# A post-norm attention and mixture-of-experts layer: Q normalisation on another engine, a reordered expert stage, and stores issued by ScalarE

### Which function is being tuned?

```python
# attention, per head
qs = softmax(q); ks = softmax(k); gl = log_sigmoid(k) / 16
S = S * exp(g_t)[..., None] + k_t[..., None] * v_t[..., None, :]   # over time
o_gla = einsum('bhk,bhkv->bhv', q_t, S)
y = softmax(causal(rope(q) @ rope(k).T * D ** -0.5)) @ v
attn_out = (0.5 * y + 0.5 * o_gla) @ Wo
x = layernorm(x + attn_out)
# experts
probs = softmax(x @ gate_w.T); topk_p, topk_i = top_k(probs, 2)
eo = (silu(x @ w1[e].T) * (x @ w2[e].T)) @ w3[e].T                  # 8 experts, inner width 176
y = sum over the two chosen e of topk_p * eo
sh = (silu(x @ sw1.T) * (x @ sw2.T)) @ sw3.T                        # inner width 352
out = layernorm(x + y + sh)
```

### Which lines change?

- In the attention `Q_NORM` goes from one VectorE instruction over 128x1024 to eight ScalarE instructions over 128x128 with a scale for each row, and the steps stand in another order (`SLOTS`, `START`).
- `expert_plan()` is reordered. All of the second sequence's router (`X1`, `LOGITS`, `BACK`, `ROUTE`, `RANK`) and its `SCATTER` stand ahead of the first sequence's slots, no longer beside them. `RU 0` to `RU 3` stand ahead of `SCATTER 0`.
- All of `SU` has its low part on GpSimd; `RU 4` to `RU 7` have it on VectorE.
- The router picks the best two from the logits. The softmax weights come later, for both sequences at once (`WEIGH`, beside slot 6).
- The first normalisation is computed a sequence at a time, and the block 1 transpose (`TURN`) uses the `y` banks.
- SyncE asks for the down weights first and the second half of the up weights after them, and doesn't store the slots; ScalarE does, after it has copied the rows out of the bank.

```diff
-POOL_LOTS = 6
+POOL_LOTS = 4
-    plan = [("STAT",), ("DEV",), ("LN", 0), ("GATE",), ("X1", 0), ("LN", 1), ("X1", 1), ("LOGITS", 0), ("LOGITS", 1), ("BACK", 0), ("BACK", 1),
-            ("ROUTE", 0, 0), ("SU", 0), ("SU", 1), ("ROUTE", 0, 1), ("SU", 2), ("SD",), ("UP", 0, 0), ("ROUTE", 0, 2), ("UP", 0, 1), ("ORDER",), ("RANK", 0), ("ROUTE", 0, 3),
-            ("DOWN", 0, 0), ("SCATTER", 0), ("RU", 0), ("UP", 0, 2), ("DOWN", 0, 1), ("RU", 1), ("UP", 1, 0), ("DOWN", 0, 2), ("RU", 2), ("SHARED", 0),
...
-    plan += slots(0, {0: [("X1", 2)], 1: [("X1", 3)], 2: [("LOGITS", 2)], 3: [("LOGITS", 3), ("BACK", 2)], 4: [("BACK", 3), ("ROUTE", 1, 0)], 6: [("ROUTE", 1, 1)],
-                      8: [("ROUTE", 1, 2)], 9: [("RANK", 1)], 10: [("ROUTE", 1, 3), ("SCATTER", 1)]})
+    plan = [("STAT", 0), ("DEV", 0), ("LN", 0), ("GATE",), ("LN", 1), ("SU", 0), ("STAT", 1), ("DEV", 1), ("X1", 0), ("SU", 1), ("TURN", 1), ("LOGITS", 0), ("SU", 2),
+            ("LOGITS", 1), ("BACK", 0), ("SD",), ("BACK", 1), ("ROUTE", 0, 0), ("ORDER",), ("RU", 0), ("UP", 0, 0), ("RU", 1), ("RANK", 0), ("ROUTE", 0, 1), ("RU", 2), ("RU", 3),
+            ("UP", 0, 1), ("DOWN", 0, 0), ("SCATTER", 0), ("LN", 2), ("LN", 3), ("UP", 0, 2), ("DOWN", 0, 1), ("RU", 4), ("UP", 1, 0), ("RU", 5), ("DOWN", 0, 2),
+            ("SHARED", 0), ("RU", 6), ("UP", 1, 1), ("DOWN", 1, 0), ("RU", 7), ("RD", 0), ("UP", 1, 2), ("DOWN", 1, 1), ("X1", 2), ("LOGITS", 2), ("DOWN", 1, 2), ("SHARED", 1),
+            ("RD", 1), ("X1", 3), ("LOGITS", 3), ("BACK", 2), ("BACK", 3), ("RD", 2), ("ROUTE", 1, 0), ("RANK", 1), ("RD", 3), ("ROUTE", 1, 1), ("SCATTER", 1)]
+    plan += slots(0, {6: [("WEIGH",)]})
...
-    return step in (("SU", 0), ("SU", 1)) or step[0] == "RD" or (step[0] == "RU" and step[1] >= POOL_LOTS)
+    return step[0] == "RD" or (step[0] == "RU" and step[1] >= POOL_LOTS)
...
@@ attention, ScalarE
+                if name == "Q_NORM":
+                    after(act, "q_pool", ("Q_GATE", step[1]))
+                    after(act, "q_dve", ("Q_GATE", step[1]))
+                    for i in range(NT):
+                        last = act.activation(q_soft[:, i, :], q_soft[:, i, :], ACT.Identity, scale=q_rec[:, i:i + 1])
+                    last.then_inc(sems["q_act"], 1)
@@ attention, VectorE
-                if name == "Q_NORM":
-                    dve.tensor_tensor(q_soft[:, :, :], q_soft[:, :, :], bcast(q_rec), ALU.mult).then_inc(sems["q_dve"], 1)
@@ experts, SyncE
                 for n in range(first, first + SLOTS_B):
-                    store(n)
                     if n + XRING - 1 < first + SLOTS_B:
                         load(n + XRING - 1)
@@ experts, ScalarE, SDOWN
                     act.activation(y_rows[:, n % YRING, :], bank_of("y", step)[:, 0:C], ACT.Copy).then_inc(S["s_out"], 1)
+                    b, s = divmod(n, SLOTS_B)
+                    upto(act, "s_out", step)
+                    act.dma_start(yg[b][s * P:(s + 1) * P, :], y_rows[:, n % YRING, :]).then_inc(rows_out[n % YRING], 16)
```

More of the change, by code:

```diff
@@ L219, in counts @@
         "Q_ROPE": {"q_dve": 1, "q_pool": 2}, "Q_ROPE_SUM": {"q_dve": 2},
-        "Q_MAX": {"q_dve": 1}, "Q_EXP": {"q_act": 1}, "Q_GATE": {"q_dve": 1, "q_pool": 1}, "Q_NORM": {"q_dve": 1},
+        "Q_MAX": {"q_dve": 1}, "Q_EXP": {"q_act": 1}, "Q_GATE": {"q_dve": 1, "q_pool": 1}, "Q_NORM": {"q_act": 1},
     }[name]
@@ L538, in handle @@
                 if name == "QG_TURN":
-                    after(pe, "q_dve", ("Q_NORM", step[2]))
+                    after(pe, "q_act", ("Q_NORM", step[2]))
                     transposes(q_soft, step[1], bank, full)
@@ L882, in handle @@
                     dve.reciprocal(q_rec[:, :], q_sum[:, :]).then_inc(sems["q_dve"], 1)
-                if name == "Q_NORM":
-                    after(dve, "q_pool", ("Q_GATE", step[1]))
-                    after(dve, "q_dve", ("Q_GATE", step[1]))
-                    dve.tensor_tensor(q_soft[:, :, :], q_soft[:, :, :], bcast(q_rec), ALU.mult).then_inc(sems["q_dve"], 1)
             walk(dve, "vector", handle)
@@ L1012, in expert_counts @@
     if name == "ROUTE":
-        return [{"route": 2, "expo": 1}, {"route": 4}, {"route": 4}, {"route": 9}][step[2]]
+        return [{"route": 5}, {"route": 9}][step[2]]
     return {
-        "STAT": {"stat": 1}, "DEV": {"dev": 1, "dev_inv": 2}, "LN": {"ln": 1}, "X1": {"c_full": 2, "x1_high": 2, "x1_low": 2},
+        "STAT": {"stat": 1}, "DEV": {"dev": 1, "dev_inv": 2}, "LN": {"ln": 1}, "X1": {"c_full": 2, "x1_high": 2, "x1_low": 2}, "WEIGH": {"weigh": 6, "expo": 2},
+        "TURN": {"first_full": 2, "x1_high": 2, "x1_low": 2},
         "GATE": {"gate_high": 1, "gate_low": 1}, "LOGITS": {"c_full": 1, "logits_moved": 1}, "BACK": {"c_full": 1, "logits": 1},
@@ L1034 @@
     "c": {"X1": ("x1_low", 2), "LOGITS": ("logits_moved", 1), "BACK": ("logits", 1), "RANK": ("route", 1), "T2": ("h_low", 1)},
-    "y": {"DOWN": ("y_done", 2), "SDOWN": ("s_out", 1)},
+    "y": {"TURN": ("x1_low", 2), "DOWN": ("y_done", 2), "SDOWN": ("s_out", 1)},
 }
@@ L1089, in experts @@
         std_all, rstd_all, shift_all = (sb(f"{n}_all", [P, B * NT]) for n in ("std", "rstd", "shift"))
-        top, total, inv = (sb(n, [P, B * NT]) for n in ("top", "total", "inv"))
+        total, inv = (sb(n, [P, B * NT]) for n in ("total", "inv"))
+        share = sb("share", [P, B * NT, K])
         logits, prob, best, place = (sb(n, [P, B * NT, E]) for n in ("logits", "prob", "best", "place"))
@@ L1135, in bank_free @@
                 if old[0] == "RANK":
-                    old = ("ROUTE", old[1], 3)
+                    old = ("ROUTE", old[1], 1)
                 pe.wait_ge(S[name], reached[old][name] - (parts - 1 - part))
@@ L1146, in tiles_of, with tiles_at, turn_of, turning @@
             return slice(i * UNIT, (i + 1) * UNIT)
+        def tiles_at(i):
+            return range(i * UNIT, (i + 1) * UNIT)
         def block_cols(i):
             return slice(i % 2 * QW, (i % 2 + 1) * QW)
+        def turn_of(i):
+            return ("TURN" if i == 1 else "X1", i)
+        def turning(step, c):
+            return bank_of("y" if step[0] == "TURN" else "c", step, c)
         def lot(step):
@@ L1192, in load @@
                 sp.dma_start(rows[:, n % XRING, :], xg[b][s * P:(s + 1) * P, :]).then_inc(rows_in[n % XRING], 16)
[L1194 to L1197, removed]
+            upto(sp, "w_low_pool", ("SD",))
+            sp.dma_start(rd_raw, down_d).then_inc(in_rd, 16)
             upto(sp, "w_low_pool", ("RU", E // 2 - 1))
@@ L1201, in _ @@
             sp.dma_start(ru_raw[1], up_d[:, 1, :, :]).then_inc(in_ru, 16)
-            upto(sp, "w_low_pool", ("SD",))
-            upto(sp, "w_low", ("SU", 1))
-            sp.dma_start(rd_raw, down_d).then_inc(in_rd, 16)
             for b in range(B):
@@ L1232, in _ @@
                 name = step[0]
-                if name == "X1":
+                if name in ("X1", "TURN"):
                     i = step[1]
@@ L1236, in _ @@
                     for c in range(CT):
-                        bank_free(pe, "c", step, c)
+                        bank_free(pe, "y" if name == "TURN" else "c", step, c)
                         for j in range(UNIT):
-                            last = pe.transpose(bank_of("c", step, c)[:, j * P:(j + 1) * P], xs[:, i * UNIT + j, c * P:(c + 1) * P], ident[:, :])
-                        last.then_inc(S["c_bank_full"], 1)
+                            last = pe.transpose(turning(step, c)[:, j * P:(j + 1) * P], xs[:, i * UNIT + j, c * P:(c + 1) * P], ident[:, :])
+                        last.then_inc(S["first_full" if name == "TURN" else "c_bank_full"], 1)
                 if name == "LOGITS":
@@ L1243, in _ @@
                     upto(pe, "gate_low", ("GATE",))
-                    upto(pe, "x1_low", ("X1", i))
+                    upto(pe, "x1_low", turn_of(i))
                     bank_free(pe, "c", step)
@@ L1258, in _ @@
                     b = step[1]
-                    upto(pe, "route", ("ROUTE", b, 2))
+                    upto(pe, "route", ("ROUTE", b, 0))
                     upto(pe, "order_moved", ("ORDER",))
@@ L1302, in _ @@
                     if s == 0:
-                        upto(pe, "route", ("ROUTE", b, 3))
+                        upto(pe, "route", ("ROUTE", b, 1))
                         weight_ready(pe, ("RU", POOL_LOTS - 1))
+                        weight_ready(pe, ("RU", RU_LOTS - 1))
                         weight_ready(pe, ("RD", RD_LOTS - 1))
@@ L1336, in _ @@
                 if name == "DEV":
+                    part = slice(step[1] * NT, (step[1] + 1) * NT)
                     act.wait_ge(S["eps_set"], 1)
-                    upto(act, "stat", ("STAT",))
-                    act.activation(std_all[:, :], mv_all[:, :, 1], ACT.Sqrt, bias=eps[:, 0:1]).then_inc(S["dev"], 1)
+                    upto(act, "stat", ("STAT", step[1]))
+                    act.activation(std_all[:, part], mv_all[:, part, 1], ACT.Sqrt, bias=eps[:, 0:1]).then_inc(S["dev"], 1)
```

(104 more changed lines are left out.)

### What does the profiler show before the change?

One profiled execution on the slowest core, in us unless ns is written; L12 is line 12 of the kernel. 1 busy time (PEld: TensorE's weight loads), 2 busy tenths in 40 slices (PEclk: granted clock), 3 DMA queues, 4 the chain that ended last, 5 costly groups with the idle time before them and its releaser, 6 DMA issues. The chain is left out here.

```text
span 1326.3 us, 24262 instructions
## 1 busy us (share of the span) xinstructions
PE 1201.9 (91%) x7978; PEld 1084.2 (82%) x7978; DVE 1038.5 (78%) x2207; ACT 850.8 (64%) x2248; POOL 871.8 (66%) x716
## 2 busy tenths in 40 slices
PE   6699999999999999999999999999989764588993
PEld 5589889889988888899898989998889643488973
DVE  3898988889888998898889898989888651553646
ACT  5677677676767686778677867776766331454541
POOL 1687787787778777887788777877788316025222
PEclk9899999999999999999999999999999977698987
DMA  5000000020001000000300000000002002335432
GB/s 178 1 17 17 9 9 9 21 96 17 1 25 33 17 1 25 1 17 8 110 1 17 17 9 2 17 9 9 5 6 81 2 6 90 97 114 159 147 96 71
DMA packets 36779, 51.95 MB, mean 39 GB/s; under 512 B 6139, under 2 KB 30587, under 8 KB 36219
## 3 DMA queue, kind: packets, MB, share of 16 engines
q1 hardware_dynamic: 33587, 42.02, 10.1%
q0 software_dynamic: 3072, 8.39, 2.0%
HBM read 38.08 MB, written 18.35 MB: 43 GB/s over the span
## 5 line engine op out<-in xcount | busy, mean ns | idle before, releaser
L919 POOL TENSOR_TENSOR probs<-probs,row_rec 128x128 f32<-128x128 f32 (+7 forms) x256 | 322.0, 1266 | 77.0 <-DVE row_rec L846 74.4
L924 POOL TENSOR_TENSOR pt_l<-pt_full,pt_h 128x512 fp32r<-128x512 f32 (+3 forms) x256 | 266.2, 1048 | 123.9 <-ACT pt_h L718 123.3
L707 ACT ACTIVATE probs<-s_bank,row_negmax 128x128 f32<-128x128 f32 (+7 forms) x256 | 189.3, 740 | 50.6 <-DVE row_negmax L841 49.6
L841 DVE CUSTOM_DVE_ANT_0 s_bank<-s_bank,causal 128x128 f32<-128x128 f32 (+7 forms) x256 | 192.0, 758 | 26.9 <-PE s_bank L552 26.8
L564 PE MATMUL ring<-ident,probs 128*128 128x128 f32 x1152 | 175.7, 274 | 3.0 <-DVE q_tl L751 0.7
L718 ACT ACTIVATE pt_h<-pt_full 128x512 fp32r<-128x512 f32 (+3 forms) x256 | 118.1, 467 | 80.6 <-DVE pt_full L783 75.3
L783 DVE TENSOR_TENSOR pt_full<-ring,tri 128x512 f32<-128x512 f32 (+3 forms) x256 | 121.5, 483 | 44.7 <-PE ring L571 44.2
L564 PEld LDWEIGHTS ring<-ident,probs 128*128 128x128 f32 x1152 | 136.3, 141 | 18.9 <-issue 3.1
L583 PE MATMUL o_bank<-pt_h,v_h 128*128 128x512 f32 (+3 forms) x384 | 146.2, 381 | 5.9 <-POOL pt_l L924 3.6
L552 PE MATMUL s_bank<-k_th,q_th 128*128 128x384 f32 (+5 forms) x384 | 144.4, 376 | 6.0 <-ACT probs L707 4.6
L583 PE MATMUL o_bank<-pt_l,v_h 128*128 128x512 f32 (+3 forms) x384 | 133.2, 347 | 0.0
(11 more groups left out here) (228 smaller groups left out, 3546.1 us busy)
## 6 DMA issues: line engine op xcount, KB each, us to landing
rows<-in_slots SPq DMA_DIRECT2D x46, 128.0 KB, 2.3
out_slots<-y_rows SPq DMA_DIRECT2D x46, 128.0 KB, 1.7
w_room<-in_L_attn_Wo_dram SPq DMA_DIRECT2D x16, 256.0 KB, 2.7
w_room<-in_L_attn_Wq_dram SPq DMA_DIRECT2D x7, 512.0 KB, 3.7
k_room<-in_up_dram SPq DMA_DIRECT2D x2, 1408.0 KB, 7.6
k_room<-in_xt_dram SPq DMA_DIRECT2D x8, 256.0 KB, 3.9
xs<-_attn_hidden_states_dram SPq DMA_DIRECT2D x1, 2048.0 KB, 9.1
in_slots<-_attn_hidden_states_dram SPq DMA_DIRECT2D x2, 896.0 KB, 10.1
```

Of the source, the lines that this page charges most:

```text
L707: act.activation(in_halves(probs[i], i, (i + 1) * P // 2), in_halves(s_bank[t % 2], i), ACT.Exp, scale=-1.0, bias=neg_max[:, i:i + 1], acc ...
L841: dve.tensor_tensor_reduce(scores, scores, mask, -1.0, 3e38, ALU.add, ALU.min, neg_max[:, i:i + 1]).then_inc(sems["row_max"], 1)
L919: pool.tensor_tensor(probs[i][:, :], probs[i][:, :], row_rec[:, i:i + 1].to_broadcast([P, (i + 1) * P]), ALU.mult).then_inc(sems["norm"], 1)
L924: pool.tensor_tensor(pt_l[:, n % RING, a:], pt_full[:, full_place(step), a:], pt_h[:, n % RING, a:].bitcast(F32), ALU.subtract).then_inc(s ...
```

### How fast was the old version?

| what | value |
|---|---|
| time, median of 3 runs | 1328.98 us (1325.96 to 1329.29) |
| the profiled execution's own time | 1328.38 us |
| its span | 1326.3 us |
| busy share of the span: TensorE, VectorE, GpSimd, ScalarE | 91%, 78%, 66%, 64% |
| TensorE busy in 60 to 500 us | 429.64 us |
| TensorE busy in 500 to 1000 us | 492.24 us |
| TensorE busy in 1130 to 1150 us | 7.51 us |
| stores of the slots' rows, issued by SyncE | 46, of 128.0 KB each |

### What was predicted before the run?

The prediction took TensorE to bound the attention and waits to bound the expert stage. Its terms, 24 + 11 + 4 - 3 = 36 us gained, gave 1293 us, from 1280 to 1309.

### Faster or slower?

Run time went down by 3.0%.

The kernel after took 1289.12 us (median of 4 runs, 1284.54 to 1292.92) against 1328.96 us before: a ratio of 0.9704, 95% interval 0.9669 to 0.9738, 39.8 us less. The profiled execution has a span of 1286.8 us, against 1326.3.

A forecast was written before the change was run, and what follows sets the result against it.

The forecast's parts named there:

- The first slot at 1122, 24 us earlier: Expert stage: with the lots split ahead of the scatter, the first slot waits only for scatter and one load; 24 us gained.
- The first 23 slots take about 60 us: Expert slots: without the second router between them and with its scatter and loads early, 71.3 us become about 60; 11 gained.
- Only the idle 1.5% of TensorE can come back: Attention: TensorE, busy 492 of 500 us, bounds it; the whole attention, new order included, gains 4 us.
- VectorE is not the limit: Attention: taking 32 normalisations of 1.48 us off VectorE frees 47 us of an engine that does not limit.
- Some 70 us: Attention: work the normalisation hands to ScalarE, priced by its copies at about 0.28 us for 128x128; ScalarE had 359 of 500 busy.
- The feared way to 1360 us: Attention: eight small ScalarE instructions per head delay exponentials, 2.2 us for each of 32 heads, 70 us lost; slower: chance 0.04.
- Stores on ScalarE lose 3 us: Slots: 46 waits and issues enter ScalarE's order, 15 us of an engine half idle there, 3 us counted as lost.
- The scatter starts some 4 us earlier: Expert stage, ahead of the slots: the shorter router should start the first scatter some 4 us earlier.
- the sum, 36 us: Whole kernel: 24 us (first slot) + 11 (first 23 slots) + 4 (attention) - 3 (stores) gained, giving 1293 us.
- the tail: Stretch behind the expert slots: forecast to stay at 47 us.

### Why was the prediction right in its sum and wrong in several of its steps?

The main cause first. Before, GpSimd split four lots of the routed up weights only after the first sequence's scatter, and those splits freed the buffer for a load of 1408 KB, so the first expert slot (a block of 128 token rows, the first of 46) started 29.5 us after the scatter's end, with TensorE nearly idle. With those splits put ahead of the scatter (two further lots moved to VectorE) and both loads of 1408 KB asked for ahead of it, the down weights first, and nothing else of the change, the kernel went from 1328.6 to 1309.2 us: 19.4 of the 39.8 us. The changed attention alone gave 9.7 (1319.0 us). The rest, about 11 us, no run made alone. The trace has the first scatter start 27.2 us after the attention, in place of 34.2 before and 37.3 in that run with the splits moved; that the shorter router brings this is argued from the trace and not shown by a run. Keeping the stores off SyncE between the sequences is 2.2 us more.

- **"The first slot at 1122, 24 us earlier": the time held, its parts did not.** It came at 1121.1. But 4 us of attention were counted beside the forecast 24, while the measured 25.4 hold the attention's 7.7; the stage itself gave 17.7. And the reason was the wrong one: the slot was to wait for the scatter and one load. It waited for the second sequence's router, which stands ahead of it in VectorE's and TensorE's order: with that router beside the slots again the first slot started at 1110.8. The prediction named the router there and gave it no price.
- **"The first 23 slots take about 60 us": right,** 59.8 in place of 71.3. Its reason too: with the router back between them they took 70.8. But the 11 us are no gain of their own. The two kernels took the same time, 1287.7 and 1289.1 us, since the first slot starts 10.3 us later for it.
- **"Only the idle 1.5% of TensorE can come back" in the attention: wrong.** The attention gave 7.7 us between the traces and 9.7 in the run with it alone, and all of it came out of busy time: its 6864 matmuls took 1014.7 us of busy time before and 1005.9 after, with 44.0 and 45.1 us idle. In a stretch of 940 us TensorE's busy time stayed at 921.8, and 57 more matmuls fitted in. The busy share of overlapping matmuls was no ceiling. The Trainium skill, "Perfetto Trace Analysis", section "Identifying the Most-Contended Engine", says that matmul busy time is no good measure of headroom and points to the share of the weight loads; here that rose from 837.53 to 844.25 us in the same stretch, so the trace agrees.
- **"VectorE is not the limit", so that taking the normalisation of Q off it gives nothing: wrong in the new order of steps.** With that normalisation back on VectorE, and all else as in the kernel after, the kernel took 1312.0 us, 22.9 more. TensorE's idle time in the attention was 10.7 us longer and its busy time 14.6 us, of which a granted clock of 0.50 in five short stretches, 20.4 us in all, explains at most some 10. That TensorE waits for VectorE's results in small pieces is argued from its list of waits, whose attributed sums grew by a few us only. In the old order of steps no run moved the normalisation, so for the kernel before this step stays open.
- **"Some 70 us" for ScalarE: about right, though not by the price it was worked out from.** The prediction took 0.28 us for each instruction of 128x128. One took 0.392 us, which the kernel before already showed for such an instruction with an operand for each row:

```profile
L625 ACT ACTIVATE q_soft<-q_room,q_negmax x256: 384/389/409, 38.3 to 1000.0; 128x128 f32<-128x128 f32 x128
```

But they overlap: six in a row took 1.86 us, and the 256 kept ScalarE busy for 78.2 us, not for the sum of their durations, 100. ScalarE's busy time in the attention rose by 57.9 us (745.9 to 803.7). The feared way to 1360 us, where these instructions hold up the exponentials, did not come. The Trainium skill, "ScalarE: Activation LUTs", section "What ACT_TABLE_LOAD costs", gives 280 ns + 0.833 ns an element for an instruction with one operand read for each partition, which makes an estimate of 387 ns for one of them; the trace agrees, with 392.
- **"Stores on ScalarE lose 3 us": wrong sign.** With them back on SyncE the kernel took 1293.7 us, 4.6 more (the intervals overlap), and the first load of the second sequence stood behind the last store of the first again: the first 23 slots took 62.1 us in place of 59.8. An issue takes 0.326 us on ScalarE, but ScalarE has time: it is busy for 32.24 of 59.80 us in the first 23 slots.
- **"The scatter starts some 4 us earlier" from a shorter router:** 7.0 us from the attention's end, though the splits now on GpSimd held up VectorE's part of the router by 5 us (below).

So the sum, 36 us of gain forecast and 39.8 measured, was near partly by luck, as errors offset each other. By the two traces the stage ahead of the slots was put too high by 6.3 us and the attention too low by 3.7, the 3 us charged for the stores did not come, and the slots and the tail gave 3.1 us more than forecast, 2.3 of them in the second 23 slots, for which the prediction had nothing.

### What carries over to other kernels?

Where an engine stands idle ahead of a stage, follow the wait back through buffers and not only through data: here a split that nobody was waiting for yet held a buffer, the buffer a load, and the load the stage. When such a load is moved, look at what else uses the DMA engines in its new place; asked for just ahead of a scatter, the two loads gave back 7 of the 19 us. And a busy share of 98% is no proof that an engine can't go faster: here the time that it took for the same matmuls shrank by 8.8 us when another engine, 88% busy, lost work and the order of steps changed. Count the finished work in a fixed stretch, or compare the busy time for the same work.

### What did the runs show of the hardware?

**Some VectorE instructions stand still while GpSimd works on SBUF.** In the kernel after, small router instructions run beside GpSimd's splits. VectorE's timeline of the kernel after:

```profile
1066.81 1.77 DVE L1449 TENSOR_TENSOR chosen<-row,place 128x64 f32<-128x64 f32 x2
...
1071.01 1.78 DVE L1459 TENSOR_TENSOR over<-rank,row 128x128 f32<-128x128 f32 x1
...
1073.15 1.28 DVE L1464 TENSOR_TENSOR pairs<-row,tiles_of 128x64 f32<-128x64 f32 x1
...
1074.72 1.33 DVE L1468 TENSOR_SCALAR tiles_base<-tiles_starts 128x8 f32<-128x8 f32 x1
```

The same instructions before, with no split in work, in VectorE's timeline of the kernel before:

```profile
1085.64 0.36 DVE L1453 TENSOR_TENSOR chosen<-row,place 128x64 f32<-128x64 f32 x2
...
1089.47 0.29 DVE L1463 TENSOR_TENSOR over<-rank,row 128x128 f32<-128x128 f32 x1
...
1090.11 0.23 DVE L1468 TENSOR_TENSOR pairs<-row,tiles_of 128x64 f32<-128x64 f32 x1
...
1090.63 0.17 DVE L1472 TENSOR_SCALAR tiles_base<-tiles_starts 128x8 f32<-128x8 f32 x1
```

GpSimd's timeline of the kernel after has the splits in those moments (in brackets the idle time before, and what ended it):

```profile
1066.68 1.68 POOL L1624 TENSOR_TENSOR ru_l<-k_room,ru_h 128x704 fp32r<-128x704 f32 x1
1070.93 5.09 POOL L1624 TENSOR_TENSOR ru_l<-k_room,ru_h 128x704 fp32r<-128x704 f32 x3 [2.57 <-ACT ru_h L1350]
```

0.36, 0.29, 0.23 and 0.17 us became 1.77, 1.78, 1.28 and 1.33 (the first of each is two instructions, of which the first alone was held, 1.64 us in place of 0.22), 5.1 us more in the path to the scatter. Each of the four that were held ends within 0.2 us of the end of a split. The reductions between them, with one input, were not held: `tiles_of` took 0.29 us with a split in work, as before. The Trainium skill, "SBUF — State Buffer", section "Who interferes with whom", states this as a port pair that VectorE and GpSimd share, held for a whole instruction, the later one blocked until the first is over, for VectorE instructions with two SBUF inputs and some with one. The trace agrees. In the second router, with GpSimd issuing a transfer or idle, the same `over` took 0.293 us.

**A scatter is slowed by loads beside it.** With two loads of 1408 KB asked for less than 2 us ahead of it, the median of the scatter's transfers from issue to landing was 4.6 us, against 2.4 in the kernel before, and one of GpSimd's instructions took 5.42 us instead of 0.96. With the same loads asked for 15 and 8 us ahead of it the scatter took 25.6 us, against 24.1 before and 34.1 with the loads just ahead of it.
